# A four-layer gated block on one core: new queue orders in stage one, an earlier sum in the late units, and a bias of three 16-bit rows

## What was changed

On TensorE, ScalarE, VectorE and GpSimd the hand-written order of a stage-one step is changed; no work is added or left out by that. TensorE: `up` 0 goes ahead of `probs_t`, each later `up` moves one place forward, `rank` goes behind `scores`, and `scores_back` ahead of `t2`. ScalarE: `silu` 0 ahead of `pt_copy`, the first copy of weights ahead of `logit_copy`, the second behind the last `hidden_high`, and the routing exponential ahead of `t2_copy`. VectorE: `ln1_stats` moves from the middle to behind `shared_out`, `shared_out` directly behind `t2_low`, `row_max` behind the last `hidden_low`, and `expert_low` 1 and 2 to the end. GpSimd: the eight scatters are split into four and four, with the next group's `rstd_of` between. SyncE's queue is as it was, but what it waits for comes at other times.

In stage three `late_out(0, 1)` goes ahead of `x2(1, ...)`; the sum is the same with its terms added in another order, and the semaphore that the two orders need is moved with it. The bias becomes three rows of bf16, made in the setup by eight VectorE instructions in place of four.

```diff
-        ones2 = keep.put("ones2", [2, P], F32R)
+        ones3 = keep.put("ones3", [3, P], BF16)
...
-        bs2 = keep.put("bs2", [2, D], F32R)
+        bs2 = keep.put("bs2", [3, D], BF16)
...
-        bs2f = w0.put("bs2f", [2, D], F32)
-        lowf = w0.put("lowf", [2, D], F32)
+        bs2f = w0.put("bs2f", [3, D], F32)
+        part = [w0.put(f"bs2_part{c}", [3, D], BF16) for c in range(3)]
+        pick = w0.put("bs2_pick", [3, D], F32)
...
-            small(bs2f, i["bs2"].partition_broadcast(2))
+            small(bs2f, i["bs2"].partition_broadcast(3))
...
-            def scatter(f, p):
+            def scatter(f, p, ks=(0, 1)):
...
-                for k in range(2):
+                for k in ks:
...
             def step(g, p, ffn=True, more=True):
                 f = g - 1
                 rstd_of(1, g, "n2_done")
+                if ffn:
+                    scatter(f, 1 - p, (0,))
                 if more:
                     rstd_of(0, g + 2, "n1_done")
                 if ffn:
-                    scatter(f, 1 - p)
+                    scatter(f, 1 - p, (1,))
 
             rstd_of(0, 0, "n1_done")
             rstd_of(0, 1, "n1_done")
...
             def step(g, p, ffn=True, nxt=True):
                 f = g - 1
                 first, second = range(2), range(2, GT)
+                if ffn:
+                    silu(f, 0)
                 pt_copy(g)
                 if nxt:
                     ln1_apply(g + 1, 1 - p, first)
                 if ffn:
-                    silu(f, 0)
+                    silu(f, 1)
+                    hidden_high(f, 0)
                 if nxt:
                     ln1_apply(g + 1, 1 - p, second)
+                expert_high(g, 0)
                 if ffn:
-                    hidden_high(f, 0)
                     logit_copy(f)
-                    silu(f, 1)
-                expert_high(g, 0)
+                    silu(f, 2)
+                    hidden_high(f, 1)
                 if nxt:
                     t1_copy(g + 1)
                 if ffn:
-                    hidden_high(f, 1)
-                    silu(f, 2)
+                    hidden_high(f, 2)
                 ln2_apply(g, p, first)
                 if ffn:
-                    hidden_high(f, 2)
                     silu(f, 3)
                 ln2_apply(g, p, second)
-                expert_high(g, 1)
                 if nxt:
                     scores_copy(g + 1)
                 if ffn:
                     hidden_high(f, 3)
-                t2_copy(g)
+                expert_high(g, 1)
                 if ffn:
                     route_exp(f)
+                t2_copy(g)
                 if nxt:
                     softmax(g + 1)
                 expert_high(g, 2)
...
                     if k == 0:
-                        mm(o, ones2, bs2, start=True, stop=False)
+                        mm(o, ones3, bs2, start=True, stop=False)
                     last = three(o, high[:, k, t], low[:, k, t], wsh[:, c, s], wsl[:, c, s], False, k == MS - 1)
...
             def step(g, b, bn, p, ffn=True, nxt=True):
 
                 f = g - 1
+                if ffn:
+                    up(f, 0)
                 probs_t(g)
                 if ffn:
-                    up(f, 0)
+                    up(f, 1)
                 else:
                     keep_warm(3)
                 values(g, b)
                 if ffn:
                     gate(f)
-                    up(f, 1)
+                    up(f, 2)
                     gate_back(f)
                 if nxt:
                     t1(g + 1, n1)
                 if ffn:
-                    up(f, 2)
-                    rank(f)
                     up(f, 3)
                 if nxt:
                     scores(g + 1, bn)
                 if ffn:
+                    rank(f)
                     down(f, 0, 2)
                 else:
                     keep_warm(6)
+                if nxt:
+                    scores_back(g + 1)
                 t2(g, p, nxt)
-                if nxt:
-                    scores_back(g + 1)
                 if ffn:
                     down(f, 2, MS)
                 if not nxt:
...
             def step(g, p, ffn=True, nxt=True, more=True):
                 f = g - 1
                 prob_scale(g)
-                residual1(g, p, g // 2)
                 if ffn:
                     hidden(f, 0)
+                residual1(g, p, g // 2)
                 ln2_stats(g, p)
                 if ffn:
                     hidden_low(f, 0)
                     hidden(f, 1)
                     route_a(f)
+                    hidden(f, 2)
                     hidden_low(f, 1)
-                    hidden(f, 2)
                     route_b(f)
-                    hidden_low(f, 2)
                 expert_low(g, 0)
                 if ffn:
+                    hidden_low(f, 2)
                     hidden(f, 3)
+                    route_d(f, 1 - p, f // 2)
+                    hidden_low(f, 3)
+                if nxt:
+                    row_max(g + 1)
+                t2_low(g)
+                if ffn:
+                    shared_out(f, 1 - p)
                 if more:
                     ln1_stats(g + 2, p, (g + 2) // 2)
                 if ffn:
-                    route_d(f, 1 - p, f // 2)
-                if nxt:
-                    row_max(g + 1)
-                if ffn:
-                    hidden_low(f, 3)
-                t2_low(g)
+                    route_c(f)
                 expert_low(g, 1)
-                if ffn:
-                    shared_out(f, 1 - p)
-                    route_c(f)
                 expert_low(g, 2)
 
-            chained(dve.memset(ones2.bitcast(F32), 1.0))
-            chained(dve.memset(upper2[:, 0:1], 0.0))
-            chained(dve.memset(upper2[:, 1:2], 1.0))
-            chained(dve.memset(upper2[0:1, 0:1], 1.0))
-            chained(dve.memset(upper2[0:1, 1:2], 0.0))
+            chained(dve.memset(ones3, 1.0))
+            chained(dve.memset(row_of[:, 0:2], 0.0))
+            chained(dve.memset(row_of[:, 2:3], 1.0))
+            chained(dve.memset(row_of[0:2, 1:2], 1.0))
+            chained(dve.memset(row_of[0:2, 2:3], 0.0))
+            chained(dve.memset(row_of[0:1, 0:1], 1.0))
+            chained(dve.memset(row_of[0:1, 1:2], 0.0))
             ln1_stats(0, 0, 0)
             ln1_stats(1, 1, 0)
 
...
             tt(gwl, gwf, gwh, ALU.subtract).then_inc(sem("bias_ready"), 1)
-            chained(cp(bs2, bs2f))
-            chained(tt(lowf, bs2f, bs2, ALU.subtract))
-            chained(ts(lowf, lowf, upper2[:, 1:2], None, ALU.mult))
-            stt(bs2, bs2, upper2[:, 0:1], lowf, ALU.mult, ALU.add).then_inc(sem("bias_ready"), 1)
+            for c in range(3):
+                chained(cp(part[c], bs2f))
+                if c < 2:
+                    chained(tt(bs2f, bs2f, part[c], ALU.subtract))
+            chained(ts(pick, part[0], row_of[:, 0:1], None, ALU.mult))
+            chained(stt(pick, part[1], row_of[:, 1:2], pick, ALU.mult, ALU.add))
+            stt(bs2, part[2], row_of[:, 2:3], pick, ALU.mult, ALU.add).then_inc(sem("bias_ready"), 1)
             dve.wait_ge(sem("gains_done"), 1)
...
-                    if GB <= u < HALVED:
+                    if 0 < u < HALVED:
...
-                    if which == 0 and u < GB and j >= now(u):
-                        dve.wait_ge(sem("shared_done"), pairs(NG) + u + 1)
+                    if which == 0 and u == 0 and j >= now(u):
+                        dve.wait_ge(sem("shared_done"), pairs(NG) + 1)
...
-                if v == 0:
-                    dve.wait_ge(sem("x2b_done"), GT * (u + 1))
+                if u == 0:
+                    dve.wait_ge(sem("x2b_done"), GT)
...
             x2(0)
             late_out(0, 0)
             stats3(0)
-            x2(1, (0,))
+            late_out(0, 1)
 
             late_hidden(1, 0)
             shift3(0, 0)
+            x2(1, (0,))
             late_low(1, 0)
+            late_hidden(1, 1)
             x2(1, (1,))
-            late_out(0, 1)
-            late_hidden(1, 1)
-            stats3(1)
             late_low(1, 1)
             late_hidden(1, 2)
+            stats3(1)
             late_low(1, 2)
-            shift3(0, 1)
             late_hidden(1, 3)
             late_low(1, 3)
+            shift3(0, 1)
             late_out(1, 0)
             late_out(1, 1)
 
```

More of the change, by code:

```diff
@@ L82, in flamingo_kernel @@
         halfpow = keep.put("halfpow", [P, 8], F32)
-        upper2 = keep.put("upper2", [2, 2], F32)
+        row_of = keep.put("row_of", [3, 3], F32)
         expert_no = keep.put("expert_no", [P, NE], F32)
@@ L1174, in step @@
                     keep_warm(6)
-                t2(g, p, nxt)
                 if nxt:
                     scores_back(g + 1)
+                t2(g, p, nxt)
                 if ffn:
```

## What the kernel has to compute

```python
x = x + tanh(g_xattn[0]) * attention(_layernorm(x), ctx, ctx, mask)     # scores, softmax, 77 keys
x = x + tanh(g_ffn[0]) * moe(_layernorm(x))                             # below
x = x + tanh(g_xattn[1]) * shared_head_attention(_layernorm(x), ctx)    # softmax over the queries
x = x + tanh(g_ffn[1]) * int_weight_ffn(_layernorm(x))                  # 768 wide, silu(gate) * up

# moe: 8 experts, two for each token, and one shared expert with biases
logits = xt @ gate_w.T + gate_b
top_w, top_i = top_k(softmax(logits), 2)
y = sum over the two of top_w * (silu(xt @ w1e.T + b1e) * (xt @ w3e.T + b3e) @ w2e.T + b2e)
z = silu(xt @ ws1.T + bs1) * (xt @ ws3.T + bs3) @ ws2.T + bs2
```

## The kernel as it stood

| | us |
|---|---|
| median of 3 runs | 706.63 |
| lowest and highest | 706.52 and 708.26 |
| the profiled execution | 710.07 |
| its span in the trace | 708.3 |

### Profiler output for the unedited kernel

How to read it: one execution, slowest core, us unless ns; L and a number is a source line. 1 busy time by engine, 2 the same in 40 slices (tenths; PEclk the granted TensorE clock), 3 DMA queues, 4 the chain that set the end, 5 groups by cost and what they waited for, 6 DMA issues and landing times.

```text
span 708.3 us, 12751 instructions
## 1 busy us (share of the span) xinstructions
PE 629.0 (89%) x3602; PEld 512.3 (72%) x3602; DVE 425.3 (60%) x1249; ACT 378.0 (53%) x836; POOL 291.5 (41%) x376
## 2 busy tenths in 40 slices
PE   6778697878899899999999999699698889999886
PEld 5567566666677688888888877577576757768775
DVE  3577567665755566666666643538838737847432
ACT  3676667767543455555555542245545554665432
POOL 4116344544344235322222237561474575323123
PEclk9799999999999999999999999899999999999999
DMA  5336246434336953333333239220121322000000
GB/s 162 98 105 191 104 152 194 131 111 139 111 94 246 290 183 106 106 105 105 107 105 106 83 110 359 63 74 1 31 67 53 89 79 71 30 1 31 31 30 31
DMA packets 57773, 75.85 MB, mean 107 GB/s; under 512 B 7200, under 2 KB 47338, under 8 KB 57450
## 3 DMA queue, kind: packets, MB, share of 16 engines
q1 hardware_dynamic: 50362, 55.89, 24.7%
q0 software_dynamic: 7344, 19.14, 8.5%
HBM read 43.68 MB, written 31.33 MB: 106 GB/s over the span
## 4 chain that ended last, share of the span: by engine, by line
PE 57%; DVE 14%; DMA 7%; ACT 7%; issue 6%; SPq 4%; POOL 3%; ACTq 0%; DVEq 0%; POOLq 0%
PE bank L1065 12%; PE bank L1067 11%; PE bank L1066 11%; DMA stage<-in_wexp 4%; DVE sl L1872 3%; PE bank L1427 3%; PE bank L1428 3%; PE bank L1027 2%; PE bank L1247 2%; PE bank L1238 2%; ACT sl L886 2%; PE bank L1407 2%; DVE xa L1795 2%; PE bank L1370 1%; PE bank L1408 1%
## 5 line engine op out<-in xcount | busy, mean ns | idle before, releaser
L524 POOL TENSOR_TENSOR yg<-yg,b 128x256 f32<-128x256 f32 x71 | 52.3, 736 | 115.5 <-ACT yg L636 115.5
L1407 PE MATMUL bank<-n4Th,wint 128*128 128x512 f32 x192 | 79.7, 415 | 10.2 <-DVE sl L1872 5.7
L1756 DVE TENSOR_TENSOR hb<-bank,b 128x512 f32<-128x512 f32 x71 | 49.1, 692 | 59.4 <-PE bank L1067 59.1
L489 POOL DMA_INDIRECT rows_by_expert<-n,pos x64 | 63.4, 991 | 37.5 <-DVE pos L1644 19.6
L1408 PE MATMUL bank<-n4Tl,wint 128*128 128x512 f32 x192 | 77.5, 404 | 0.0
L586 POOL TENSOR_TENSOR g3l<-sl,g3h 128x512 fp32r<-128x512 f32 x36 | 46.4, 1291 | 65.7 <-ACT g3h L636 65.6
L568 POOL DMA_INDIRECT yr<-expert_out,out_row x64 | 63.5, 993 | 22.3 <-issue 18.1
L636 ACT ACTIVATE hTh<-bank 128x256 fp32r<-128x256 f32 x71 | 27.2, 384 | 82.0 <-PE bank L1247 82.0
L1427 PE MATMUL bank<-wint,g3h 128*128 128x256 f32 x192 | 50.8, 303 | 12.1 <-DVE sl L1872 12.1
L636 ACT ACTIVATE g3h<-sl 128x512 fp32r<-128x512 f32 x60 | 37.8, 629 | 40.8 <-DVE sl L1872 31.4
L1065 PE MATMUL bank<-w13h,xTh 128*128 x142 | 56.4, 397 | 0.2 <-DVE xTl L1763 0.2
(11 more groups left out here) (256 smaller groups left out, 1819.9 us busy)
## 6 DMA issues: line engine op xcount, KB each, us to landing
xg<-rows_by_expert SPq DMA_DIRECT2D x71, 128.0 KB, 2.0
expert_out<-yg SPq DMA_DIRECT2D x71, 128.0 KB, 1.7
stage<-in_wexp SPq DMA_DIRECT2D x24, 256.0 KB, 5.7
xin<-in_x SPq DMA_DIRECT2D x8, 512.0 KB, 5.9
x_shared<-x SPq DMA_DIRECT2D x8, 512.0 KB, 3.3
xa<-x_shared SPq DMA_DIRECT2D x4, 1024.0 KB, 10.8
out<-ost SPq DMA_DIRECT2D x8, 512.0 KB, 2.9
wint<-in_wint POOLq DMA_DIRECT2D x3, 768.0 KB, 9.7
```

Source lines behind the costliest of these rows:

```text
L489: pool.indirect_dma_start(out=xs, out_offset=bass.IndirectOffsetOnAxis(ap=pos[p][:, k, j:j + 1], axis=0), in_=n2[p][:, j, :], in_offset=No ...
L524: pool.tensor_tensor(yg[s], yg[s], b2[:, bass.ds(e, 1), :].rearrange("p a d -> p (a d)"), ALU.add)\
L1407: mm(o, s, n4Th[c][:, k, :], start=(k == 0), stop=False)
```

## Timing with the edit

New time over old: 0.9623, so faster.

| | before | after |
|---|---|---|
| median of 8 runs, us | 706.63 (703.97 to 708.26) | 680.08 (678.39 to 681.96) |
| profiled execution, us | 710.07 | 677.51 |
| its span, granted clock | 708.3, 0.96 | 675.7, 0.971 |

The ratio is 0.9623 (95% interval 0.9603 to 0.9642): 26.6 us less, against 28.6 forecast.

A forecast was written before the change was run, and what follows sets the result against it. TensorE, busy 89%, was taken to lose time in stage one, a ring through a DMA, and around the first late unit. Stage one -19.3, late unit -7.7 and bias -1.6 make -28.6: from 706.63 to 678.0 us, range 669 to 690.

The forecast's parts named there:

- Stage one -19.3: All steps of stage one plus setup under the new queue order: 19.3 us less, between -10 and -26.
- Late unit -7.7: Late unit 0's sums moved ahead of the gathered rows' sums, ending TensorE's 6.37 wait: -7.7 us, bounds -6.0 and -8.5.
- Bias -1.6: Bias matmul as three bf16 rows: 0.1 us on each of 16 tiles, -1.6 in all, 0 to -6.
- Mark to store, 3.7: Stage-one step, from its first t2 transpose (the mark) to the x_shared store: 3.7 us, before 4.59.
- Store to landing, 8.0: Stage-one step, from x_shared store to landing of the first third of an expert's weights: unchanged, 8.0 us.
- Landing to next mark, 8.3: Stage-one step, from the weights' landing to the next step's first t2 transpose: 8.3 us, before 10.83.
- The second gate: Split scatter's last rows, issued about 2 us later, hold ln2_apply, so the next mark comes at 21.3 us.
- A: Rival: stage one's landing wait moves rather than goes, TensorE stands and cools; stage one -9.5, total 688; chance 0.17.
- B: Rival: only the late unit pays, stage one's waits reappear elsewhere in full; 697.5 us; chance 0.06.
- D: Rival: slower, as the weights' landing slips among bunched transfers; 714 us at 14 us after the store; chance 0.03.
- C: Rival: nothing cools, scatter lands in time, steps 3 to 5 at 20.0; or bias loses 0.29; 672 to 674; chance 0.08.
- E: Rival: the bias edit does nothing, forecast holds within its range, 679.6 us; chance 0.66 together with the forecast.

The follow-up runs named there:

- experiment 2: Changed kernel with GpSimd's stage one queue as before (next but one group's rstd first, then all eight scatters unsplit): 701.1 us, ratio 0.992 against the kernel before.
- experiment 3: Changed kernel with rank put back ahead of the last up on TensorE: 689.1 us, ratio 0.975 against the kernel before.
- the bias runs: Kernel before with only the three-row bf16 bias: 706.9 us, ratio 0.999; changed kernel with the old two-row 4-byte bias: 681.9, ratio 0.962.
- three moves: Changed kernel with five scatters ahead of rstd, logits' copy ahead of the weights', and bias as 128 bf16 rows: 672.2 us, ratio 0.953 against the kernel before.

## Afterwards

### Why the prediction was right, and where it was not

- **Sum.** 678.0 forecast, 680.1 measured. Stage one -19.3: -17.7 alone by the runs, -18.7 and -22.3 by two traces. Late unit -7.7: -10.0 by the runs, 7.65 and 7.66 against the trace of before, up to 8.9 against others. Bias -1.6: -0.5 and 0. By the runs stage one was taken 1.6 too large and the bias 1.1 or more, the late unit 2.3 too small; the first two lie within their intervals, the last just outside, and the errors offset each other.
- **Mark to store, 3.7**: 76.9 to 80.60, as forecast. In step 4 it is 4.5, as there ScalarE comes late with `n2Th` (1.9 behind the mark, 1.1 in step 3).
- **Store to landing, 8.0: the step that failed.** The weights are not waited for in steps 3 to 6; they were there within 6.5. I took their transfer time over from before because SyncE's queue was unchanged. In after the median of all such transfers is 3.7 against 5.7; `load_x` is issued 4.2 behind them and not 3.0, and half of the scatters are out before. What shortens the transfer was not tried by itself (the kernel with unsplit scatters has 3.7 too, so it is not the split). The landing is still close: with the layer norm sums in their old place ScalarE waits 0.84 for it in step 3. In step 2 it binds as forecast.
- **Landing to next mark, 8.3**: from the copy of the weights at 87.07 to 95.70 it is 8.6. But this stretch no longer starts at a landing, and it holds a wait of 1.06 that the prediction's does not, so the likeness of the two numbers proves nothing.
- **The second gate.** I saw that the place was `ln2_apply`, and that the last scatter comes about 2 later in the step, which it does (its issue ends at 89.51 in step 3, 12.6 behind the mark; before it was at 92.38, 10.6 behind a mark at 81.81). What follows was too long: I had 4.6 to 4.7 from there to `ln2_apply`, and it is 2.7 (89.51 to 92.25). And in steps 3, 4 and 6 of after the last to come is not the landing but `rstd`, which stands in GpSimd's queue behind the same scatter. The two are close, and which is last changes: in step 2 of after it is the landing (1.35), and in steps 3 to 5 of the kernel with stage one alone too (1.35, 1.81, 1.85), in steps of 19.1, 20.4 and 20.5. Its step 4:

```profile
112.96 1.09 ACT L654 ACTIVATE n<-x,nb,rstd 128x256 f32<-128x256 f32 x2 [1.81 <-DMA rows_by_expert<-n,pos]
```

So the gate is the last scatter's place in GpSimd's queue, by either way, and the steps that it binds take 18.8 to 20.5 where I had 21.3. The prediction called the split of the scatters a delay of 2. Against the queue of before that is so; against the unsplit queue with VectorE's new order it is worth 21 in all (experiment 2), which the prediction did not see. The mean of steps 3 to 5 came out at 19.9 for 20.7. That was the middle between a ring that did not bind and a gate that was too long, so it is luck that it came so near.
- **Steps.** Forecast 18.1, 24.4, 20.7 three times, 20.0, 24.0. In after 19.8, 22.9, 18.8, 19.7, 21.1, 18.9, 24.7; at full clock step 1 takes 18.2 to 18.5 in five other kernels with the new order, and step 2 is 24.7 to 24.8 in four kernels with it. Setup +0.3 can't be told from the spread of the first mark; it has six VectorE instructions more (x1255 for x1249), not four. Step 7 came 4.3 shorter and not 5.0: the stop at `probs_t`, 1.4, was filled, but TensorE now stands 2.08 for the shared sums there.
- **Rank.** Its stop was rightly put on the ring. The prediction let it and the cold clock behind it carry 2.5 of a step (10.83 - 8.3); put back alone it costs about 1 in each of steps 3 to 6 and 8.8 in all (experiment 3). In step 7 of its trace it costs 3.6, where the prediction had 1.4 for the stop and 1.7 for the clock.
- **Rivals.** A named a cooling wait in each step. In step 2 it came: TensorE waits for the logits. In the others what came is a wait for the shared sums, 10.0 in 6, which no part of the prediction has, and of steps 3 to 6 it cools one. B is refuted, as stage one pays (its sum, 706.6 - 9.3, is 697.3, not 697.5). So is D: the landing came earlier, not later. C's time for steps 3 to 5 came, by another cause. E, and the forecast's -1.6 too, fit what the bias runs can tell.
- **What would show it.** `routed`, the stop in the late unit and the bias matmul (0.21 start to start) came as listed. The marks of steps 3 to 5 came 18.8 to 21.1 apart and not 20 to 21.5, and ScalarE's 1 to 2 for the weights ahead of `logitT` came in no step but the second.
- **Bias.** 0.10 a tile was right; whether 16 tiles of it show can't be told from the times. The Trainium skill (TensorE: Matmul & The Clock Gate, "Why this matters for your kernels") says a matmul over 32 rows takes as long as one over 128. For the matmul by itself the trace agrees, 0.28 with three rows and with 128. For its place between 128-row matmuls it does not: the next one starts 0.21 behind it with three rows and 0.03 with 128, and the three-row tile takes 0.29 more than the same tile with 128 rows.

### What to carry to other kernels

When a queue is reordered, follow the small engine as well: a factor of four small GpSimd instructions (89.58 to 92.16 in step 3) behind four scatters of about 1.27 each was a gate of a ring whose three large engines had all been rearranged. Unsplitting the scatters cost 21 us, and moving one more ahead was worth another 4. A transfer's landing time is not a property of the transfer: where its neighbours move, bound it from below too, and ask what gates the step if it lands early. Read the waits step by step, as one step of a loop can hang on what the others don't: the weights' landing held step 2 alone. And the clock behind a stop can't be read off the stop's length: of two stops of 2.06 and 2.07 in the changed kernel one cooled TensorE and the other didn't.

### Not expected of the hardware

A bias of three rows costs more than one padded to 128 (0.76 against 0.47 a tile, four matmuls each). With three moves steps 3 and 5 ran partly at 1.2 GHz (0.51 over 3 us) although their work was shorter, and the time stayed at 672; that the clock gave the gain back is a guess, and waits in the late units took part of it.
